# A transformer layer on eight cores: the last head pair's way to the output projection rearranged, with other places for mixing and weight loads, and reciprocals spread in high and low parts

### What does this kernel compute?

```python
def attn(x, w_qkv, w_out):                    # 16 heads of 32
    q, k, v = split(x @ w_qkv)
    scores = einsum('bqhd,bkhd->bhqk', q / sqrt(32), k)
    scores = where(causal_mask, scores, -1e10)
    out = einsum('bhqk,bkhd->bqhd', softmax(scores), v).reshape(b, s, 512)
    return out @ w_out

def ffn(x, SU_ug, SU_dp, Wscale_ug, Wscale_dp, W_up, W_gate, W_down):   # inner size 2048
    x = fwht(x * SU_ug) / 64
    up = x @ W_up.T * (Wscale_ug[:2048] * 64)
    gate = x @ W_gate.T * (Wscale_ug[2048:] * 64)
    x = fwht(silu(gate) * up * SU_dp) / 64
    return x @ W_down.T * (Wscale_dp * 64)

x = layernorm(x + attn(x, ...))
x = layernorm(x + ffn(x, ...))
```

### What was edited?

Six things change. (1) ScalarE copies the last pair's even head only, and VectorE copies the odd one; the sums of the last pair are stored ahead of its halves, with a semaphore of their own. (2) For blocks 2 and 3 VectorE splits the reciprocals in a high and a low part, two DMAs put them in 8 rows, and one f32r product of 8 rows spreads them, in place of one f32 product of 4 rows. (3) On VectorE, mixing of tile 0 stands ahead of the last pair's copy, that of tile 1 behind the first layer norm's statistics; all four residual splits stand behind the last reciprocal. (4) On TensorE, all residual products stand ahead of the last block's products. (5) ScalarE rounds the weights of tile 1 behind the transform, and GpSimd splits those of tile 0 ahead of the two rotations. (6) The loads of two quarters of the down weights and of the output weights are issued from inside the loop over tiles.

```diff
-        select = sb("select", [KT, P], F32)
+        select = sb("select", [2 * KT, P], F32)
+        select_r = sb("select_f32r", [2 * KT, P], F32R)
...
# SyncE, store_o
+                    if pair == PAIRED - 1:
+                        sp.wait_ge(last_out, 1)
+                        for one in range(2):
+                            sp.dma_start(sum_cols[1][(row0 + one) * DH:(row0 + one + 1) * DH, :],
+                                         o_out[1][one * ODD_HEAD + DH:one * ODD_HEAD + VW, :]).then_inc(last_sums, 16)
                     for one in range(2):
...
-                        sp.dma_start(sum_cols[kt % 2][dst, :],
-                                     o_out[pair % 2][first + DH:first + VW, :]).then_inc(o_st[pair % 4], 16)
+                        if pair < PAIRED - 1:
+                            sp.dma_start(sum_cols[kt % 2][dst, :],
+                                         o_out[pair % 2][first + DH:first + VW, :]).then_inc(o_st[pair % 4], 16)
...
# SyncE, load_inverse
-                    sp.dma_start(sums[kt % 2], sum_cols[kt % 2]).then_inc(inverse_ld[kt % 2], 16)
+                    if kt < 2:
+                        sp.dma_start(sums[kt % 2], sum_cols[kt % 2]).then_inc(inverse_ld[kt % 2], 16)
+                        return
+                    for part in range(2):
+                        sp.dma_start(words(sums_parts[kt % 2][part * KT:(part + 1) * KT, :]),
+                                     words(inverse_part[kt % 2][part][:, :])).then_inc(inverse_ld[kt % 2], 16)
...
-                for i in range(2):
-                    sp.dma_start(wd_raw[i], io["wd"][i]).then_inc(wd_ld[i], 16)
+                sp.dma_start(wd_raw[0], io["wd"][0]).then_inc(wd_ld[0], 16)
...
-                sp.wait_ge(bf_done, BUTTERFLY)
-                sp.dma_start(wd_raw[3], io["wd"][3]).then_inc(wd_ld[3], 16)
-                sp.wait_ge(consts_done, 1)
-                sp.dma_start(wo_raw, io["wout"]).then_inc(wo_ld, 16)
...
+                    if g == PER_PAIR + 1:
+                        sp.dma_start(wd_raw[1], io["wd"][1]).then_inc(wd_ld[1], 16)
+                    if g == 2 * PER_PAIR + 1:
+                        sp.wait_ge(bf_done, BUTTERFLY)
+                        sp.dma_start(wd_raw[3], io["wd"][3]).then_inc(wd_ld[3], 16)
+                    if g == 3 * PER_PAIR + 1:
+                        sp.wait_ge(consts_done, 1)
+                        sp.dma_start(wo_raw, io["wout"]).then_inc(wo_ld, 16)
...
# GpSimd
+                low_wug(0)
                 for r in rots_at(0):
                     low_rot(r)
-                low_wug(0)
                 low_wug(1)
...
# ScalarE
-                pair_out(PAIRED - 1)
+                act.wait_ge(pv_done, NT)
+                act.wait_ge(o_st[1], 128)
+                nc.scalar.copy(o_out[1][0:VW, :], psum[0:VW, OUT_BANKS[1] * BANK:OUT_BANKS[1] * BANK + QN]).then_inc(o_read, 1)
...
                 high_wug(0)
-                high_wug(1)
...
                     nc.scalar.copy(xt[0][:, k, :], bank(k)).then_inc(xt_hi, 1)
+                high_wug(1)
                 load_table(ACT.Silu)
...
# VectorE
                 def inverse(kt):
...
                     nc.vector.reciprocal(sum_cols[kt % 2], sum_cols[kt % 2]).then_inc(inverse_done, 1)
+                    if kt >= 2:
+                        dve.wait_ge(inverse_done, 3 * (kt - 2) + 3)
+                        nc.vector.tensor_copy(inverse_part[kt % 2][0][:, :], sum_cols[kt % 2]).then_inc(inverse_done, 1)
+                        dve.wait_ge(inverse_done, 3 * (kt - 2) + 4)
+                        nc.vector.tensor_tensor(inverse_part[kt % 2][1][:, :], sum_cols[kt % 2],
+                                                words(inverse_part[kt % 2][0][:, :]),
+                                                ALU.subtract).then_inc(inverse_done, 1)
...
-                row_item(AT[("inverse", 2, 0)])
-                o_low(2)
...
+                row_item(AT[("inverse", 2, 0)])
+                dve.wait_ge(pv_done, NT - LAG)
+                mix(0)
+                dve.wait_ge(pv_done, NT)
+                dve.wait_ge(o_st[1], 128)
+                odd = slice(ODD_HEAD, ODD_HEAD + VW)
+                nc.vector.tensor_copy(o_out[1][odd, :], psum[odd, OUT_BANKS[1] * BANK:OUT_BANKS[1] * BANK + QN]
+                                      ).then_inc(last_out, 1)
+                o_low(2)
...
-                residual_low(0)
                 inverse(3)
-                for t in range(1, TT):
+                for t in range(TT):
                     residual_low(t)
-                dve.wait_ge(pv_done, NT)
-                mix(0)
                 n = AT[("inverse", 3, 0)]
                 dve.wait_ge(rows_full, n + 1)
+                dve.wait_ge(o_st[3], 96)
...
-                mix(1)
...
                 inverse_std(TT - 1)
+                mix(1)
...
# TensorE
-                        pe.wait_ge(inverse_ld[h % 2], 16 * (h // 2 + 1))
-                        mm = nc.tensor.matmul(out, select[:, :], sums[h % 2], start=True, stop=True)
+                        if h < 2:
+                            pe.wait_ge(inverse_ld[h], 16)
+                            mm = nc.tensor.matmul(out, select[0:KT, :], sums[h], start=True, stop=True)
+                        else:
+                            pe.wait_ge(inverse_ld[h % 2], 48)
+                            mm = nc.tensor.matmul(out, select_r[:, :], sums_parts[h % 2], start=True, stop=True)
...
+                for t in range(TT):
+                    pe.wait_ge(res_done, t + 1)
+                    for part in range(2):
+                        nc.tensor.matmul(bank(t), eye_r[:, :], x_res[part][:, t, :], start=False, stop=False)
                 for half in range(2):
-                    tiles = range(half * TT // 2, (half + 1) * TT // 2)
-                    for t in tiles:
-                        pe.wait_ge(res_done, t + 1)
-                        for part in range(2):
-                            nc.tensor.matmul(bank(t), eye_r[:, :], x_res[part][:, t, :], start=False, stop=False)
                     pe.wait_ge(o_split, 2 + half)
-                    for t in tiles:
+                    for t in range(half * TT // 2, (half + 1) * TT // 2):
                         product(t, KT - 1).then_inc(y_full, 1)
```

More of the change, by code:

```diff
@@ L179, in build @@
         had = [sb(f"hadamard{s}", [P, P], F32R) for s in range(2)]
-        select = sb("select", [KT, P], F32)
+        select = sb("select", [2 * KT, P], F32)
+        select_r = sb("select_f32r", [2 * KT, P], F32R)
+        inverse_part = [[sb(f"inverse_part{part}_{s}", [P, QN * KT // P], F32R) for part in range(2)] for s in range(2)]
         neg = [sb(f"neg_max{s}", [P, 16], F32) for s in range(2)]
@@ L231, in build @@
         wo = [at(f"wo{s}", STACKS + s * 2048, [KT, D], F32R) for s in range(2)]
+        sums_parts = [at(f"sums_parts{s}", XR + 21504 + s * QN, [QN], F32R, 2 * KT) for s in range(2)]
         row_mask = at("row_mask", XR + 22528, [BANK])
@@ L285, in build @@
         o_st = [sem(f"o_stored{s}") for s in range(4)]
+        last_out, last_sums = sem("last_odd_head_read"), sem("last_sums_stored")
         inverse_done = sem("inverse_done")
@@ L422, in load_inverse @@
                 def load_inverse(kt):
-                    sp.wait_ge(inverse_done, kt + 1)
+                    sp.wait_ge(inverse_done, kt + 1 if kt < 2 else 3 * (kt - 1) + 2)
                     if kt >= 2:
                         sp.wait_ge(rows_full, AT[("inverse", kt - 2, 0)] + 1)
-                    sp.dma_start(sums[kt % 2], sum_cols[kt % 2]).then_inc(inverse_ld[kt % 2], 16)
+                    if kt < 2:
[4 more added lines that the diff above has]
+                                     words(inverse_part[kt % 2][part][:, :])).then_inc(inverse_ld[kt % 2], 16)
                 sp.dma_start(wd_raw[2], io["wd"][2]).then_inc(wd_ld[2], 16)
@@ L668, in _ @@
                 high_wug(0)
-                high_wug(1)
                 act.wait_ge(small_ld, 64)
-                act.wait_ge(scales_done, 4)
+                act.wait_ge(scales_done, 5)
                 for t in range(TT):
@@ L765, in _ @@
                 dve.wait_ge(small_ld, 64)
+                nc.vector.tensor_copy(select_r[:, :], select[:, :]).then_inc(scales_done, 1)
                 nc.vector.tensor_scalar(su_ug[:, :], su_ug[:, :], float(D) ** -0.5, None, ALU.mult).then_inc(scales_done, 1)
                 nc.vector.tensor_tensor(ws[:, 0:FT], ws[:, 0:FT], su_dp[:, :], ALU.mult).then_inc(scales_done, 1)
-                dve.wait_ge(scales_done, 3)
+                dve.wait_ge(scales_done, 4)
                 nc.vector.tensor_scalar(ws[:, 0:FT], ws[:, 0:FT], float(INTER) ** -0.5, None,
@@ L772, in inverse @@
                 def inverse(kt):
-                    for pair in (2 * kt, 2 * kt + 1):
-                        dve.wait_ge(o_st[pair % 4], 64 * (pair // 4 + 1))
-                    nc.vector.reciprocal(sum_cols[kt % 2], sum_cols[kt % 2]).then_inc(inverse_done, 1)
```

(13 more changed lines are left out.)

### What did one profiled run look like?

The page is one execution under the profiler, slowest core; times in us unless marked ns, Lnnn a source line. Parts: engine busy times, 40 slices in busy tenths (PEclk is TensorE's granted clock), DMA queues, the critical chain, the costliest instruction groups (busy, mean ns, idle before and its releaser), DMA issues.

```text
span 326.5 us, 4326 instructions; the slowest of 8 cores (322.3 to 326.9 us)
## 1 busy us (share of the span) xinstructions
PE 311.9 (96%) x1581; PEld 230.5 (71%) x1581; DVE 178.1 (55%) x368; ACT 141.1 (43%) x209; POOL 177.9 (54%) x89
## 2 busy tenths in 40 slices
PE   4899999999999999999997999999999999999993
PEld 1688888876565555555665888888888888888882
DVE  0743616788666656662297777465564552322265
ACT  2235621215545545578648564545435444122210
POOL 4616299939999999991045075674665750000000
PEclk9699999999999999999999999999999999999998
DMA  5969999998735670132321042321311000000002
GB/s 66 294 168 210 397 216 222 263 276 295 199 87 113 133 157 18 26 123 83 97 66 65 23 164 73 112 83 64 128 67 64 0 2 0 0 2 1 1 32 96
DMA packets 14829, 36.63 MB, mean 112 GB/s; under 512 B 3844, under 2 KB 4696, under 8 KB 13784
## 3 DMA queue, kind: packets, MB, share of 16 engines
q1 hardware_dynamic: 14808, 36.36, 40.3%
HBM read 26.80 MB, written 5.24 MB: 98 GB/s over the span
## 4 chain that ended last, share of the span: by engine, by line
PE 86%; DVE 7%; DMA 3%; ACT 1%; SPq 1%; issue 1%; DVEq 0%
PE psum L1168 27%; PE psum L1075 11%; PE psum L1193 11%; PE psum L1004 8%; PE psum L971 7%; PE psum L1033 7%; PE psum L1057 6%; PE psum L1030 3%; DMA raw<-in_wqkv 2%; PE psum L1155 2%; PE psum L1061 1%; PE psum L1138 1%; DVE x_own_res_lo L849 1%; PE psum L995 1%; DVE stats L884 1%; DVE wug_mixed L845 1%
## 5 line engine op out<-in xcount | busy, mean ns | idle before, releaser
L1168 PE MATMUL psum<-xt,wug_part 128*128 128x512 f32 x384 | 90.1, 390 | 0.0
L1168 PEld LDWEIGHTS psum<-xt,wug_part 128*128 128x128 f32 x384 | 72.1, 188 | 15.6
L555 POOL TENSOR_TENSOR wug_part<-wug_mixed,wug_part 128x1024 fp32r<-128x1024 f32 x16 | 39.2, 2455 | 45.0 <-ACT wug_part L627 45.0
L634 ACT ACTIVATE probs<-psum 128x1024 f32<-128x1024 f32 (+1 forms) x40 | 37.6, 940 | 34.8 <-PE psum L1061 34.6
L797 DVE CUSTOM_DVE_ANT_0 masked_rows<-psum,row_mask 128x256 f32<-128x256 f32 (+1 forms) x64 | 34.2, 557 | 17.5 <-PE psum L1004 16.3
L1193 PE MATMUL psum<-wd_hi,h_part 128*128 128x512 f32 (+1 forms) x136 | 39.9, 376 | 0.0
L1075 PE MATMUL psum<-probs,v_all 128*33 128x512 f32 (+7 forms) x256 | 38.4, 413 | 0.0
L1004 PE MATMUL psum<-k_stacks,q_stacks 96*128 96x512 f32 (+1 forms) x96 | 36.9, 413 | 0.1
L845 DVE TENSOR_TENSOR wug_mixed<-wug_raw 128x512 f32<-128x512 f32 x32 | 30.6, 999 | 0.3 <-POOL wug_part L555 0.3
L910 DVE SCALAR_TENSOR_TENSOR hidden<-psum,ws_ug,silu 128x512 f32<-128x512 f32 x16 | 12.0, 752 | 34.3 <-PE psum L1168 32.8
L561 POOL TENSOR_TENSOR rot_part<-wd_raw,rot_part 128x512 fp32r<-128x512 f32 x16 | 21.1, 1320 | 15.2 <-ACT rot_part L656 15.2
(11 more groups left out here) (112 smaller groups left out, 423.6 us busy)
## 6 DMA issues: line engine op xcount, KB each, us to landing
wug_raw<-in_wug SPq DMA_DIRECT2D x16, 512.0 KB, 3.4
wd_raw<-in_wd SPq DMA_DIRECT2D x4, 1024.0 KB, 10.9
q_stacks<-q_parts SPq DMA_DIRECT2D x24, 128.0 KB, 3.8
k_stacks<-stage_k SPq DMA_DIRECT2D x24, 128.0 KB, 3.8
k_stacks<-k_parts SPq DMA_DIRECT2D x12, 256.0 KB, 5.0
q_parts<-stage_q SPq DMA_DIRECT2D x4, 512.0 KB, 11.0
k_parts<-stage_k SPq DMA_DIRECT2D x2, 1024.0 KB, 8.4
raw<-in_wqkv SPq DMA_DIRECT2D x7, 256.0 KB, 7.5
```

Of the source, the lines that this page charges most:

```text
L555: nc.gpsimd.tensor_tensor(wug[f % 3][1], mixed_of(f), words(wug[f % 3][0]), ALU.subtract).then_inc(wug_done, 1)
L634: nc.scalar.activation(probs[g % NP][:, 0:n], bank(2 * (g % 2), n), ACT.Exp, scale=SCALE).then_inc(exp_done, 1)
L1168: mm = nc.tensor.matmul(bank(banks[f % 2]), wug[f % 3][wp][:, which, k, :], xt[xp][:, k, :], start=n == 0 and x == 0, stop=n == KT - 1 and ...
```

### How long did it take before?

| what | us |
| --- | --- |
| time, median of 3 runs (lowest, highest) | 328.85 (328.05, 330.11) |
| the profiled execution: its own time | 329.61 |
| the profiled execution: span of the slowest core | 326.9 (core 5; all cores 322.3 to 326.9) |
| mean granted TensorE clock of the cores | 0.987 to 0.998 |
| TensorE busy, on the page | 311.9 (96% of the span) |
| VectorE, ScalarE, GpSimd busy, on the page | 178.1, 141.1, 177.9 |
| the two copies of the last pair's output, one after the other (ScalarE, line 615) | 159.17 to 160.35 |
| the last reciprocal's product with `select` begins | 166.75 |
| the last tile's mean and variance are there (VectorE, line 886) | 175.68 |
| the first gate and up products follow on without a break from (TensorE, line 1168) | 182.70 |

### What happened to the run time?

The edit cost 0.59% of the run time.

| | before | with the change |
| --- | --- | --- |
| time, median us (lowest, highest), 15 runs each | 330.11 (328.05, 361.0) | 331.94 (329.71, 338.4) |
| ratio to before, 95% interval | 1 | 1.0059 [1.0034, 1.0084] |
| profiled execution: span of the slowest core | 326.9 | 329.2 |
| the same: spans of all cores | 322.3 to 326.9 | 320.3 to 329.2 |
| first score product to first projection product, by core | 86.2 to 87.4 | 85.6 to 90.3 |

The forecast was 326.6 us, which is 2.2 us less than the 328.85 us of the three runs known then. The change is slower by 0.6%, about 1.9 us. The highest times are of executions in a slower state that some executions of every kernel here fall into, and the ratio leaves those out.

A forecast was written before the change was run, and what follows sets the result against it. TensorE was taken to bound the kernel nearly everywhere, except a chain through other engines between the last product with V and the first gate products. Terms 0.7 + 0.9 + 0.6 = 2.2 us gave 326.6 us, range 325.2 to 328.2.

The forecast's parts named there:

- The moved loads: Weight loads issued inside the loop over tiles: they feed GpSimd, whose work ends well before anybody waits; given nothing.
- A cheaper reciprocal product: Ahead of the last three products with V: 1.05 us falls to some 0.23, starting the tail about 0.7 us sooner.
- The last block's earlier start: After the first projection product: sums come sooner, residual products fill the wait, 45 products end at 169.4, not 170.30; 0.9 us.
- The statistics freed of a mixing step: Layer norm on VectorE: mixing 1 no longer precedes the statistics, which start at about 171.2, not 171.79; 0.6 us.
- That the gained time stays gained: From the tail to the kernel's end: the three gains were summed in full to 2.2 us, with nothing taken off.
- The strongest way to a slower kernel: Last pair: odd head's copy waits behind mixing 0 for late weights; sums some 4 us late, about 330.5 us; no own chance.

### Why was the prediction wrong?

The main cause of the slower time is the move of the three weight loads into the loop over tiles. Moved alone, in the kernel before, they cost 1.1% (ratio 1.0110, interval 1.0052 to 1.0168), more than the 0.6% that the whole change lost. Taking the move out of the change brought it from 1.0059 to 1.0014, with intervals that overlap; taking it out with TensorE's pauses in the layer norm filled in both kernels brought it from 1.0074 [1.0034, 1.0113] to 0.9949 [0.9917, 0.9982], well apart.

**The moved loads were given no price. This is the step that failed.** The prediction put the three moved weight loads at nothing, arguing that they feed GpSimd, whose work ends long before anybody waits for it. That was about who reads the data. It also held that ahead of the last product with V TensorE sets the time nearly everywhere. The price was paid by who else was loading: in the new places each of two 1 MB loads is issued 0.47 us behind the last of six query and key loads (core 0), and the DMA engines then run full (share 1.01 to 1.03) in windows where they had little to do before (0.08 and 0.20). The key rows of head pairs 4 and 5 landed up to 8.0 us after issue on the slowest core, against at most 6.4 before on the same core, and TensorE waited up to 3.1 us per core. Over all traces the last key load of pair 5 took 5.7 to 8.8 us (median 6.7) in the three kernels with the loads moved, and 5.4 to 6.7 (median 5.7) in the four without. The warning was in the kernel before: three of its eight cores already waited 0.2 to 1.1 us for the same key rows, so this stretch had next to no slack. The Trainium skill, in "DMA: Bandwidth & Descriptors", section "Queues, rings and completion order", says that a later descriptor may finish its write before an earlier one, and that completion isn't first in, first out for one issuing engine. No run here shows a load overtaken (on core 0 after the change the 1 MB landed at 93.6 us, the last key load ahead of it at 91.1); what the traces show is that the last key load issued ahead of the 1 MB took longer with it behind.

**A wait can cost more than its length.** The prediction had no term for the clock. In the kernel with the loads moved alone, two key waits of 3.0 us together on one core were followed by some 17 us at a granted clock of 0.50 (1.2 GHz), and that core's attention took 97.1 us in place of about 87. TensorE reads busy all through such a stretch (4.00 of 4.00 us), so a busy TensorE isn't always near the end of what it can give: eight products with V took 1.85 us there and 0.99 elsewhere. In the seven traces every fall of the clock in attention stood at or within 2 us of the end of a wait for a load. Of the 17 longest of these waits (1.39 to 2.69 us) 14 were followed by a fall, and three (1.44, 1.89 and 2.03 us) were not. Key waits of 1.4 us or more came 12 times on the 24 cores of the kernels with the loads moved, and twice on the 32 cores of the others. The Trainium skill, in "TensorE: Matmul & The Clock Gate", section "What's actually happening", says that the throttled level is the default and that activity releases it; the 14 falls agree with that, and the three waits without one show that the length of a wait alone doesn't decide.

**A cheaper reciprocal product: the mechanism right, the size in part by luck.** Ahead of the last three products with V, one 8-row f32r product takes the place of an f32 product in two passes. Expected were 0.7 us; the product went from 1.05 to 0.42 us, so 0.63. By the prediction's own price of 0.23 us for the new product the term would have been 0.82; the rounding down to 0.7 hid most of the miss.

**The last block's earlier start: the mechanism right, the size half.** With its operands there sooner and all residual products set ahead of it, the last block was to begin 0.9 us earlier behind the first projection product. Measured: 0.47 us, 10.78 in place of 11.25. The prediction let 45 products pass at 0.23 us each. By the row that it took this from (33 products in 7.77 us) each costs 0.235, which takes away some 0.25 us, and one of the 45 is the second 8-row product, which takes 0.43 us of the chain; that is the other 0.2.

**The statistics freed of a mixing step: right, a little smaller.** On VectorE a mixing step no longer stands in front of the layer norm's statistics. Expected 0.6 us; the statistics now begin 0.90 us behind the last block's first product and not 1.40, so 0.50. The three terms sum to about 1.6 us in place of 2.2. Five of the eight cores show no clock fall here, and three of them show the gain whole: 22.5 us from the first projection product to the first gate product, against 23.4 to 23.5 before, and 0.63 in front of it.

**That the gained time stays gained: missed.** The prediction let the gain of the stretch reach the end of the kernel. TensorE now arrives earlier at the layer norm's transposes, whose input VectorE's statistics set, and waits 0.97 us there in place of 0.41 to 0.46. On three of eight cores the granted clock then fell to 0.50, and the stretch from the projection to the gate products took up to 24.8 us. Ten products with unread results in these pauses left no core of 16 at the lower level there, against 6 of 16 without them. With the loads in their old places they brought the time from 1.0014 to 0.9949 (their intervals just meet at 0.998); with the loads moved they brought nothing (1.0059 without, 1.0074 with), since there the slowest cores are those that waited for keys; in the kernel before, nothing either (0.9998). So this is a second cause: plain in the traces, and seen in the time only once the first is gone, and there only just.

**The strongest way to a slower kernel was named at the wrong transfer.** The prediction feared that the weights for mixing would land late and hold up the copy of the last odd head behind them. That does happen: on one core of the change it cost TensorE 0.8 us, and on one core with the loads put back 1.5 us. In the change that core was not among the slowest (325.1 us of 329.2); the keys were the transfer that counted.

**The range was drawn round one core.** The metric is the slowest of eight. With the loads put back the average core gained 1.2 us (326.3 to 325.1) while the slowest gained nothing (329.3 and 329.5). A change that makes most cores a little faster and a few, not always the same ones, a good deal slower gains nothing or loses.

What stays open: with the loads in their old places two cores still fell to 1.2 GHz in attention in both kernels with the rest of the change, and none in the two without it. In each of the two kernels one fall came behind a key wait, the other at about 72 us behind a wait for row maxima at the start of attention. One execution of each is too little to say whether the rest of the change has a part in that. Which of the three loads costs how much is open too, as they were moved together.

### What carries over to other kernels?

Before a prefetch is moved, look at which other loads are in flight at the new place and how much slack their readers have, not only at when its own reader needs it: a wait of 0.2 to 1.1 us for a load in the trace before says that there is next to no slack. When a chain beside TensorE is shortened unevenly, look at where TensorE now waits instead; short pauses in a row can cost the clock behind them. A few products with unread results there were worth about 0.65% here, and only in the kernel without the moved loads. On eight cores, read the spread over cores before and after, as the slowest decides.

### What was not expected of the hardware?

- After waits of much the same length the granted clock fell to 0.50 on some cores and not on others: a wait of 1.39 us was followed by a fall, one of 2.03 us was not. Core 0 of the change kept 1.00 after its first wait (1.27 us), and fell after the second one (1.80 us).
- Once at the lower level in attention, a core stayed there for 3.4, 6.8, 10.2 or 17.1 us; in the longest of these TensorE's busy time has no pause.
- An 8-row f32r product of 512 columns alone, between two other products, takes 0.42 to 0.43 us of the chain on core 0 of the change, nearly twice the 0.235 of a 128-row one in a long row (33 in 7.77 us).
